# Keys and queries into the layout by heads: DMAs through DRAM in place of TensorE with ScalarE and VectorE copies

## The chip, the core and the metric

The kernel runs on one core of one Trainium2 chip. The metric is the device time of one execution in microseconds (us). The engines are TensorE (PE; its weight loads are shown as PEld), VectorE (DVE), ScalarE (ACT), GpSimd (POOL) and SyncE (SP). SP does no arithmetic here: it issues the plain DMAs (SPq in the rows). POOL issues the gathers (indirect DMAs), and does nothing else.

## The reference

A block of a model over 4 images and a text: a shifted convolution with patch embedding makes 3136 tokens of width 128 from each image, 128 text tokens are appended, and then one attention layer with 8 heads of 16 and one feed-forward layer with product keys follow.

```python
h = _L0_tok_ref(x, conv_w, conv_b, lin_w, lin_b)         # 4 x 3136 x 128
h = jnp.concatenate([h, txt], axis=1)                    # 4 x 3264 x 128
h = h + _L0_attn_ref(_layernorm(h), Wq, Wk, Wv, bq, bk, bv, Wo, bo)
h = h + _L0_ffn_ref(_layernorm(h), Wq, bq, keys, w_down_embed, w_up_embed)

# attention, 8 heads of width 16
Q = einsum('bsd,hde->bhse', x, Wq) + bq;  K = ... Wk + bk;  V = ... Wv + bv
attn = softmax(einsum('bhqe,bhke->bhqk', Q, K) / 4)
# feed-forward: per token and head the 8 best of 128 x 128 pairs of sub-keys
s, idx = top_k(sub_scores, 8); best_s, best_pos = top_k(all sums, 8)
w_down = w_down_embed[indices]; w_up = w_up_embed[indices]       # 64 rows of each per token
x = gelu(einsum('nd,nhkd->nhk', q_tok, w_down)) * softmax(best_s)
out = einsum('nhk,nhkd->nd', x, w_up)
```

## The kernel before

**Stages.** After a setup the kernel goes through 4 images. For each there is one build, in which tokens, keys and values of the whole image are made, and then 13 supertiles of 256 query rows (`Q = 256`, 52 in all). Each engine has its own program with the same stages (`schedule`); semaphores join them. Nothing reorders an engine's program: what stands behind a wait, waits too.

**The build** goes through 7 chunks of 512 tokens (`NCH`, the last has 192). For chunk c PE turns the token rows of c (L1162), runs the 12 taps of the convolution for step c + 2 (`tok`, L1125, two fp32 passes a tap; there are 7 steps, so chunks 5 and 6 have none), waits for the normed rows, turns them back (L1177), and multiplies them with the weights of the keys (L1184) and of the values (L1188, L1189). ACT takes every result out of PSUM (L531, L557, L564, L569, L572). DVE norms the rows (L752 to L765, with 15 small steps of a reciprocal root between) and splits the fp32 keys into three bf16 parts, `split` (L717 to L720), into the tile `parts`, a view of `shared`.

**The layout by heads.** Scores are a bf16 product in which a key stands as 96 rows: six slots of 16 (`KPART = (0, 0, 1, 1, 0, 2)`, which of the three parts stands in which slot), for each head apart (`kst`, shown as key_stack, 128 x 8 x 3328). The keys come out of the split with all 8 heads stacked over 128 partitions, so 16 rows of each head and part have to move to other partitions. The queries of a supertile are split in the same way (`qparts`) and laid into `qst` (query_stack, with `QPART`).

**How they get there.** PE multiplies the parts with a 0/1 matrix `selw`: `place_parts` (L1075), 4 matmuls for one head and one chunk, into bank MISC (even heads) or PV (odd heads). DVE copies even heads to `kst` (L744), ACT odd heads (L538). These 8 steps of chunk c - 1 stand between the taps of chunk c; those of the last chunk stand behind the build. For the queries of a supertile there are 4 steps of two heads (`place_q`), each copied by ACT (L602): in a row in the first supertile of an image, else among the work of heads 2, 4 and 6 of the supertile before and of head 0 of its own.

**Supertiles.** For each head PE makes rows of scores for the row maxima (`row_chunk`, L1231, 2 x 7 chunks, which DVE reduces, L878), scores (L1318), which ACT exponentiates (L637), and the weighted sum (L1280). The feed-forward part of the supertile before runs among this: DVE picks 64 table rows per token (`idx`, L985), POOL gathers them (L491, 128 gathers of 128 rows of 1 KB for a supertile, a ring of 64), DVE multiplies (L808), ACT scales (L597), PE sums (`ups`, L1211). POOL may put a gather into the ring only when `ups` has read what stood there.

**SP's program.** In the build, for each chunk: the load of an image slab for step c + 2 (L437, when the taps of the slab before it in the same buffer are through), then, when ACT has copied the token rows (`hrow_ready`), their store to DRAM (L452). In a supertile: the load of 256 token rows (L464) and two stores of results (L470).

## Time and profile before

| | us |
|---|---|
| median of 3 runs | 9310.74 (9304.22 to 9311.01) |
| the profiled execution | 9313.13 |
| its span | 9311.3 |
| PE busy | 8067.1 (87%) |
| DVE busy | 7598.0 (82%) |
| POOL busy | 6381.4 (69%) |
| ACT busy | 5709.0 (61%) |
| mean granted TensorE clock | 0.94 |

The share of busy time is a mean over stages with different limits. The chain of waits, followed back from the end, and the waits of each engine say what sets the time of a stage. The rows below are from one execution; times are from the span's start. The builds of the four images begin at about 60, 2245, 4515 and 6780 us; the rows of a build are those of the second image.

### The profile page before, as it was taken

Reading aid. Unit: us, or ns where it says so; the run is one execution under the profiler, and the core shown is the slowest. Engines: PE = TensorE matmul, PEld = TensorE weight load, DVE = VectorE, ACT = ScalarE, POOL = GpSimd, SP = SyncE. Lnnn points to the kernel's source line nnn. Section 1 sums busy time; section 2 is a strip of 40 time slices with the busy share of each in tenths; the row PEclk is TensorE's granted clock in tenths of the full one; section 3 lists DMA queues with packets and bytes.
Section 4 is the critical chain, followed back from the end, with each engine's and each line's share of the span. In section 5 each row is a group of like instructions: output and inputs, shape, how many; then the busy total and the mean of one; then the engine's idle time right before and its main releaser. Section 6 shows DMA issues by size and latency. Waiting matters only on the chain.

```text
span 9311.3 us, 203494 instructions
## 1 busy us (share of the span) xinstructions
PE 8067.1 (87%) x50772; PEld 3282.8 (35%) x50772; DVE 7598.0 (82%) x35866; ACT 5709.0 (61%) x14000; POOL 6381.4 (69%) x6660
## 2 busy tenths in 40 slices
PE   7988888889898888888888888888889888888883
PEld 3333333333333333333333333333333333333331
DVE  5888888886798888888588888888858888888873
ACT  1666666664566666666366666666636666666662
POOL 0277777776377777777457777777727777777777
PEclk8999999999899999999999999999989999999986
DMA  1133333334133333333323333333322333333332
GB/s 52 35 107 107 108 106 107 106 107 123 55 91 107 107 107 107 107 107 107 100 67 99 108 107 107 107 107 108 107 76 83 107 107 107 108 106 108 106 107 82
DMA packets 369467, 923.05 MB, mean 99 GB/s; under 512 B 112025, under 2 KB 155164, under 8 KB 368156
## 3 DMA queue, kind: packets, MB, share of 16 engines
q0 software_dynamic: 315392, 856.06, 32.3%
q1 hardware_dynamic: 52764, 52.02, 1.8%
q8 instruction: 517, 8.47, 0.4%
q14 instruction: 794, 6.50, 0.2%
HBM read 894.01 MB, written 13.63 MB: 97 GB/s over the span
## 4 chain that ended last, share of the span: by engine, by line
POOL 58%; issue 21%; PE 12%; DVE 7%; ACT 1%; DMA 1%; POOLq 0%; DVEq 0%; ACTq 0%
POOL gathered L491 58%; PE bank L1125 3%; DVE mxp L878 2%; PE bank L1075 2%; PE bank L1211 1%; PE bank L1280 1%; PE bank L1318 1%; PE bank L1231 1%; DMA gathered<-in_table,idx 1%; DVE gathered L808 1%; DVE shared L943 0%; PE bank L1240 0%; PE bank L1188 0%; DVE xd L808 0%; PE bank L1184 0%
## 5 line engine op out<-in xcount | busy, mean ns | idle before, releaser
L491 POOL DMA_INDIRECT gathered<-in_table,idx x6656 | 6381.2, 959 | 2913.5 <-issue 2047.1
L637 ACT ACTIVATE probs<-bank 128x512 f32<-128x512 f32 x5408 | 3164.7, 593 | 1983.8 <-PE bank L1318 1899.5
L878 DVE TENSOR_REDUCE mxp<-bank 128x1 f32<-128x512 f32 (+1 forms) x5824 | 3473.3, 635 | 706.7 <-PE bank L1231 633.9
L1231 PE MATMUL bank<-key_stack,query_stack 96*128 96x512 bf16 (+1 forms) x5824 | 2081.6, 378 | 638.6 <-DVE mxp L878 632.0
L597 ACT ACTIVATE gathered<-gathered,gv 128x128 f32<-128x128 f32 x6656 | 2352.9, 392 | 177.3 <-DVE gv L854 163.2
L1318 PE MATMUL bank<-query_stack,key_stack 128*128 128x256 bf16 x10816 | 2121.2, 281 | 106.0 <-issue 98.6
L1211 PE MATMUL bank<-gathered,idf 128*128 128x512 f32 x3328 | 1940.3, 668 | 208.7 <-ACT gathered L597 193.0
L808 DVE CUSTOM_DVE_ANT_0 gathered<-x2c,gathered 128x128 f32<-128x128 f32 x6656 | 1800.7, 280 | 387.4 <-DMA gathered<-in_table,idx 385.1
L1280 PE MATMUL bank<-probs,values 128*32 128x256 f32 x21632 | 1930.6, 405 | 0.7 <-ACT probs L637 0.6
L1318 PEld LDWEIGHTS bank<-query_stack,key_stack 128*128 128x128 bf16 x10816 | 865.2, 102 | 2098.1 <-issue 1740.3
L1231 PEld LDWEIGHTS bank<-key_stack,query_stack 96*128 96x128 bf16 x5824 | 581.4, 100 | 1010.9 <-DVE mxp L878 922.7
L1211 PEld LDWEIGHTS bank<-gathered,idf 128*128 128x128 f32 x3328 | 550.4, 200 | 741.9 <-ACT gathered L597 470.4
L1280 PEld LDWEIGHTS bank<-probs,values 128*32 128x32 f32 x21632 | 468.4, 110 | 820.6 <-issue 424.6
L808 DVE DVE_READ_ACCUMULATOR2_ANT xd<- 128x1 f32 x6656 | 537.1, 81 | 0.1
L938 DVE MAX8 shared<-bank 128x8 f32<-128x128 f32 x1664 | 366.7, 282 | 151.0 <-PE bank L1241 150.8
L1240 PE MATMUL bank<-w_s,shared 128*128 128x512 f32 x832 | 452.8, 626 | 0.0
L943 DVE FIND_INDEX8 shared<-shared,bank 128x8 uint32<-128x128 f32 x1664 | 451.8, 290 | 0.9 <-issue 0.9
L589 ACT ACTIVATE ge<-gz 128x16 f32<-128x16 f32 x416 | 89.3, 215 | 524.5 <-DVE gz L842 518.9
L1254 PEld LDWEIGHTS bank<-selv,o_t 128*128 128x128 f32 x1664 | 262.8, 202 | 65.6 <-issue 45.6
L615 ACT ACTIVATE o_t<-bank 128x256 f32<-128x256 f32 x416 | 159.8, 384 | 181.5 <-PE bank L1280 160.1
L1254 PE MATMUL bank<-selv,o_t 128*128 128x17 f32 x1664 | 230.4, 253 | 23.4 <-ACT query_stack L602 23.2
L608 ACT ACTIVATE query_stack<-bank 32x256 bf16<-32x256 f32 x416 | 156.9, 377 | 129.7 <-PE bank L1247 121.1
(137 smaller groups left out, 4983.1 us busy)
## 6 DMA issues: line engine op xcount, KB each, us to landing
gathered<-in_table,idx POOLq DMA_INDIRECT x6656
probs<-in_x SPq DMA_DIRECT2D x12, 1008.0 KB, 6.5
slab<-in_x SPq DMA_DIRECT2D x8, 1008.0 KB, 5.3
slab<-in_x SPq DMA_DIRECT2D x8, 952.0 KB, 5.3
hres<-h_rows SPq DMA_DIRECT2D x52, 128.0 KB
out_rows<-ostage SPq DMA_DIRECT2D x104, 64.0 KB
h_rows<-hrow SPq DMA_DIRECT2D x24, 256.0 KB, 2.4
gathered<-in_conv_w SPq DMA_DIRECT2D x1, 640.0 KB
```

The source lines that it names most:

```text
L491: pool.indirect_dma_start(gat[0:rows, (j % RING) * PAIR + k, :], None, table, bass.IndirectOffsetOnAxis(ap=idx[a][0:rows, col:col + 1], ax ...
L597: act.activation(row, row, ACT.Copy, scale=gv[:, j % 2, k:k + 1]).then_inc(row_scaled, 1)
L637: act.activation(probs[:, n % 4, :], SCORES[n % 2][:, :], ACT.Exp, scale=E ** -0.5)\
L808: dve.tensor_tensor_reduce(row, x2c[:, j // 4, :], row, 1.0, 0.0, ALU.mult, ALU.add, xd[:, j % 2, k:k + 1]).then_inc(dots_done, 1)
L878: dve.tensor_reduce(mxp[:, a, c:c + 1], ROWS[row_bank(n, h, i)][:, 0:CW[c]], AX_X, ALU.max).then_inc(r_free, 1)
L943: last = dve.max_index(i8[:, h, c, :], s8[:, h, c, :], scores[:, i * NE:(i + 1) * NE])
L1211: pe.matmul(UP[:, :].rearrange("p (q d) -> p q d", q=QUAD), idf[:, :], gat[:, s0:s0 + QUAD, D:2 * D], start=(u % 64 == 0), stop=(u % 64 == ...
L1231: pe.matmul(ROWS[row_bank(n, h, i)][:, 0:CW[c]], qst[0:SROWS, h, a * P:(a + 1) * P], kst[0:SROWS, h, c * CH:c * CH + CW[c]], start=True, s ...
L1240: pe.matmul(scores[:, :], x2t[:, a * P:(a + 1) * P], w_s[:, c4 * 512:(c4 + 1) * 512], start=True, stop=False)
L1254: last = pe.matmul(MISC[:, 17 * a:17 * a + 17], o_t[:, a * P:(a + 1) * P], selv[:, :], start=True, stop=True)
L1280: last = pe.matmul(PV[32 * (t % 4):32 * (t % 4) + 32, 0:Q], vals_sb[:, v0:v0 + 32], probs[:, n % 4, k * Q:(k + 1) * Q], start=(t < 4), sto ...
L1318: last = pe.matmul(SCORES[n % 2][:, k * Q:(k + 1) * Q], kst[:, h, t * P:(t + 1) * P], qst[:, h, :], start=True, stop=True)
```

## The change

PE's `place_parts`, the matrix `selw` (its load and its cast), the ACT and DVE copies and the semaphores around them are gone. In their place SP stores the three bf16 parts of a chunk's keys to a DRAM scratch `k_parts` (`store_keys`, one DMA), and fetches them from there into the six slots of `kst` with six DMAs, each of 16 partitions x 8 heads x 512 columns (`place_keys`). The queries go through `q_parts` in the same way: one store, then for each pair of heads six DMAs of 16 partitions x 2 heads x 256 columns (`place_queries`), 24 in a supertile. The order on SP is written out. A store waits until its parts are split; a placing waits until the store has landed (`kparts_stored`, `qparts_stored`); the row chunks on PE wait for the placing (`k_placed`, in the first supertile of an image, and `q_placed`); the next split on DVE waits for the store. SP itself waits for the last placed keys before it leaves the build, and for each pair of heads before it issues the next pair.

```diff
@@ SP, build
+                def store_keys(c):
+                    sp.wait_ge(kparts_ready, b * NCH + c + 1)
+                    if c >= 2:
+                        sp.wait_ge(k_placed[c % 2], NPART * dma_count(b, c - 2))
+                    sp.dma_start(k_dram[c % 2 * P:c % 2 * P + P, :, 0:CW[c]], parts[:, :, 0:CW[c]])\
+                        .then_inc(kparts_stored[c % 2], 16)
+                def place_keys(c):
+                    sp.wait_ge(kparts_stored[c % 2], dma_count(b, c))
+                    for r in range(NPART):
+                        by_head = k_dram[c % 2 * P:c % 2 * P + P, KPART[r], 0:CW[c]].rearrange("(h e) n -> e h n", e=E)
+                        sp.dma_start(kst[r * E:(r + 1) * E, :, c * CH:c * CH + CW[c]], by_head).then_inc(k_placed[c % 2], 16)
...
                     sp.dma_start(rows.rearrange("(t p) d -> p t d", p=P), hrow[:, c % 2, 0:CT[c], :])\
                         .then_inc(hrow_stored[c % 2], 16)
+                    if c:
+                        store_keys(c - 1)
+                    if c >= 2:
+                        place_keys(c - 2)
+                store_keys(NCH - 1)
+                place_keys(NCH - 2)
+                place_keys(NCH - 1)
...
+                sp.wait_ge(k_placed[0], NPART * dma_count(b, NCH - 1))
+                sp.wait_ge(k_placed[1], NPART * dma_count(b, NCH - 2))
@@ SP, supertile
+                def store_queries(n):
+                    sp.wait_ge(qparts_ready, n + 1)
+                    sp.dma_start(q_dram[:, :, :], qparts[:, :, :]).then_inc(qparts_stored, 16)
+                def place_queries(n, u):
+                    sp.wait_ge(qparts_stored, (n + 1) * 16)
+                    if u or not zero(n):
+                        sp.wait_ge(q_placed, (n * 4 + u) * NPART * 16)
+                    if not zero(n):
+                        sp.wait_ge(x_ready, (n - 1) * PER_X + (2 * u + 2) * XCH)
+                    for r in range(NPART):
+                        by_head = q_dram[2 * u * E:2 * (u + 1) * E, QPART[r], :].rearrange("(h e) q -> e h q", e=E)
+                        sp.dma_start(qst[r * E:(r + 1) * E, 2 * u:2 * u + 2, :], by_head).then_inc(q_placed, 16)
+                if att and not taken:
+                    store_queries(g)
+                    for u in range(4):
+                        place_queries(g, u)
+                elif att:
+                    place_queries(g, 3)
...
+                if ahead:
+                    store_queries(g + 1)
+                    place_queries(g + 1, 0)
...
+                if ahead:
+                    place_queries(g + 1, 1)
+                    place_queries(g + 1, 2)
@@ DVE, build
-                    place(c - 1, 0)
...
-                    place(c - 1, 2)
                     rsqrt(nt, step)
-                    place(c - 1, 4)
...
-                    place(c - 1, 6)
                     dve.wait_ge(kf_ready, b * NCH + c + 1)
-                    if c or not zero(b):
-                        dve.wait_ge(place_ready, (b * NCH + c) * H)
+                    if c:
+                        dve.wait_ge(kparts_stored[(c - 1) % 2], dma_count(b, c - 1))
                     split(work_f[:, 0:w], parts, w, step).then_inc(kparts_ready, 1)
@@ PE, build
-                        tok(c + 2, 0, 2)
-                        for h in range(H):
-                            place(c - 1, h)
-                            tok(c + 2, *((2 * h + 2, 2 * h + 4) if h < 2 else (h + 4, h + 5)))
+                    tok(c + 2)
...
-                for h in range(H):
-                    place(NCH - 1, h)
@@ PE, row_chunk
+                    if i == 0 and h % 2 == 0:
+                        pe.wait_ge(q_placed, (n * 4 + h // 2 + 1) * NPART * 16)
+                    if keys_of is not None and a == 0:
+                        pe.wait_ge(k_placed[c % 2], NPART * dma_count(keys_of, c))
```

On PE, chunk 1 of a build stood before as follows: L1162 turns the token rows, L1125 are taps, L1075 the placing of the chunk before.

```order
L1162 MATMUL bank<-idf,h_t 128x128 x4
L1125 MATMUL bank<-probs,w_tap 128x448 x2
L1075 MATMUL bank<-shared,selw 32x512 x4
L1125 MATMUL bank<-probs,w_tap 128x448 x2
L1075 MATMUL bank<-shared,selw 32x512 x4
L1125 MATMUL bank<-probs,w_tap 128x8x55
L1125 MATMUL bank<-probs,w_tap 128x448
L1075 MATMUL bank<-shared,selw 32x512 x4
```

It now stands like this (L1185 is the old L1162, L1158 the old L1125, L1194 the old L1177).

```order
L1185 MATMUL bank<-idf,h_t 128x128 x4
L1158 MATMUL bank<-probs,w_tap 128x448 x4
L1158 MATMUL bank<-probs,w_tap 128x8x55
L1158 MATMUL bank<-probs,w_tap 128x448
L1158 MATMUL bank<-probs,w_tap 128x8x55
L1158 MATMUL bank<-probs,w_tap 128x448
L1158 MATMUL bank<-probs,w_tap 128x8x55
L1158 MATMUL bank<-probs,w_tap 128x448
L1158 MATMUL bank<-probs,w_tap 128x8x55
L1158 MATMUL bank<-probs,w_tap 128x448
L1194 MATMUL bank<-idf,query_stack 128x128 x4
```

The 8 groups of 4 matmuls are gone from between the taps, which now follow each other.

On SP, the chunks 1 to 4 of a build stood before as follows (L437 are slab loads, L452 stores of token rows).

```order
L452 DMA h_rows<-hrow 128x4x128
L437 DMA slab<-in_x 128x2016
L452 DMA h_rows<-hrow 128x4x128
L437 DMA probs<-in_x 128x2016
L452 DMA h_rows<-hrow 128x4x128
L437 DMA slab<-in_x 128x1904
```

Now seven more DMAs stand between a store of token rows (L472) and the slab load behind it (L438) from the third chunk on.

```order
L472 DMA h_rows<-hrow 128x4x128
L448 DMA k_parts<-shared 128x1536
L438 DMA slab<-in_x 128x2016
L472 DMA h_rows<-hrow 128x4x128
L448 DMA k_parts<-shared 128x1536
L457 DMA key_stack<-k_parts 16x8x512 x6
L438 DMA probs<-in_x 128x2016
L472 DMA h_rows<-hrow 128x4x128
L448 DMA k_parts<-shared 128x1536
L457 DMA key_stack<-k_parts 16x8x512 x6
L438 DMA slab<-in_x 128x1904
```

So only the loads of steps 5 and 6 come to stand behind six placing DMAs.

On SP, the end of a build and the first supertile now read as follows (L499 stores the query parts, L513 places them, L532 loads token rows); before there was nothing but the stores of token rows and the load.

```order
L472 DMA h_rows<-hrow 128x2x128
L448 DMA k_parts<-shared 128x1536
L457 DMA key_stack<-k_parts 16x8x512 x6
L448 DMA k_parts<-shared 384x1x192
L457 DMA key_stack<-k_parts 16x8x512 x6
L457 DMA key_stack<-k_parts 16x8x192 x6
L499 DMA q_parts<-qparts 128x768
L513 DMA query_stack<-q_parts 16x2x256 x24
L532 DMA hres<-h_rows 128x2x128
```

Between the split of the last chunk's keys and the first row chunk SP thus issues one store, 12 placing DMAs, one store and 6 placing DMAs, with waits for landings between.

## Rows read from the trace of the kernel before

**Rows 1.** Waits of POOL, whole span: us in total, times, longest us.

```profile
POOL gathered L491 <- issue: 2047.1, 6621, 14.9
POOL gathered L491 <- PE bank L1211: 461.4, 33, 152.8
POOL gathered L491 <- DVE idx L985: 404.9, 2, 390.4
```

**Rows 2.** POOL's gathers in two stretches: length, busy (count), PEclk, DMA share, GB/s.

```profile
2250.00:2293.00 43.00, 32.64 (x35) 1.00 0.60 190
1500.00:1543.00 43.00, 32.64 (x35) 0.92 0.37 105
```

**Rows 3.** Timeline of PE, build of the second image: start us, us, operation.

```profile
2266.83 0.66 PE L1162 MATMUL bank<-idf,h_t 128*128 128x128 f32 x4 [0.72 <-ACT h_t L531]
...
2276.91 0.60 PE L1177 MATMUL bank<-idf,query_stack 128*128 128x128 f32 x4
...
2281.44 0.66 PE L1162 MATMUL bank<-idf,h_t 128*128 128x128 f32 x4
...
2363.99 0.66 PE L1162 MATMUL bank<-idf,h_t 128*128 128x128 f32 x4
...
2374.21 1.12 PE L1177 MATMUL bank<-idf,query_stack 128*128 128x128 f32 x4
...
2382.57 0.69 PE L1162 MATMUL bank<-idf,h_t 128*128 128x128 f32 x2 [0.45 <-ACT h_t L549]
...
2391.46 0.44 PE L1177 MATMUL bank<-idf,query_stack 128*128 128x128 f32 x2
```

**Rows 4.** Timeline of ACT and DVE, same build: token rows copied, normed rows written.

```profile
2267.63 0.60 ACT L557 ACTIVATE hrow<-bank 128x512 f32<-128x512 f32 x1 [0.86 <-PE bank L1162]
...
2273.03 1.11 DVE L765 TENSOR_SCALAR query_stack<-hrow,mv,ln 128x128 f32<-128x128 f32 x4 [0.37 <-DVE ln L732]
...
2364.82 0.60 ACT L557 ACTIVATE hrow<-bank 128x512 f32<-128x512 f32 x1
...
2383.43 0.39 ACT L557 ACTIVATE hrow<-bank 128x256 f32<-128x256 f32 x1 [0.92 <-PE bank L1162]
```

**Rows 5.** Timeline, end of that build and start of the first supertile.

```profile
2395.22 0.36 DVE L720 TENSOR_TENSOR shared<-oneh,shared 128x192 bf16<-128x192 f32 x1
...
2399.96 1.19 PE L1216 MATMUL bank<-h_t,wq_sb 128*128 128x256 f32 x2 [0.51 <-ACT key_stack L538]
...
2402.82 0.43 DVE L720 TENSOR_TENSOR qparts<-oneh,qparts 128x256 bf16<-128x256 f32 x1
...
2410.38 3.52 PE L1231 MATMUL bank<-key_stack,query_stack 96*128 96x512 bf16 x7 [0.78 <-ACT query_stack L602]
```

**Rows 6.** Timeline of SP's queue: DMAs of the setup, and two in the build.

```profile
3.16 2.00 SPq L424 DMA_DIRECT2D gathered<-in_ffn_keys_t  x1
...
7.20 0.43 SPq L424 DMA_DIRECT2D wv_sb<-in_wv  x1
7.67 0.43 SPq L424 DMA_DIRECT2D wo_sb<-in_wo  x1
...
2283.02 0.41 SPq L452 DMA_DIRECT2D h_rows<-hrow  x1
...
2283.68 0.33 SPq L437 DMA_DIRECT2D slab<-in_x  x1
```

**Rows 7.** DMA issues of the page: count, KB each, median us from issue to landing.

```profile
slab<-in_x SPq DMA_DIRECT2D x8, 1008.0 KB, 5.3
...
h_rows<-hrow SPq DMA_DIRECT2D x24, 256.0 KB, 2.4
...
h_rows<-hrow SPq DMA_DIRECT2D x4, 128.0 KB, 1.8
```

**Rows 8.** Stretches of the same build: length, PE, PEld, DVE, ACT, POOL busy, PEclk, DMA share, GB/s.

```profile
2267.00:2281.00 14.00, 13.22 (x44) 6.83 (x44) 5.48 (x29) 2.40 (x4) 10.41 (x11) 1.00 0.63 196
...
2372.00:2382.00 10.00, 8.74 (x27) 4.40 (x27) 4.28 (x10) 2.13 (x4) 0.00 (x0) 0.50 0.00 0
```

More of the change, by code:

```diff
@@ L463, in supertile @@
                         sp.wait_ge(h1_ready, g)
+                        settled(sp)
                     sp.dma_start(hres[:, :, :], h_dram[bass.ds(g * Q, Q), :].rearrange("(t p) d -> p t d", p=P))\
                         .then_inc(hres_in, 16)
+                if ahead:
+                    store_queries(g + 1)
+                    place_queries(g + 1, 0)
                 if left:
-                    for a in range(2):
-                        sp.wait_ge(out_ready, (g - 2) * 2 + a + 1)
-                        sp.dma_start(out[bass.ds((g - 2) * Q + a * P, P), :], ostage[:, a, :]).then_inc(out_stored[a], 16)
+                    store_out(0)
+                if ahead:
+                    place_queries(g + 1, 1)
+                    place_queries(g + 1, 2)
+                if left:
+                    store_out(1)
             schedule(sp, setup, build, supertile)
@@ L532, in tok @@
                                    bias=cols[:, 2:3]).then_inc(tok_copied, 1)
-                def place(c):
-                    for h in range(1, H, 2):
-                        act.wait_ge(place_ready, (b * NCH + c) * H + h + 1)
-                        act.activation(kst[0:SROWS, h, c * CH:c * CH + CW[c]], PV[0:SROWS, 0:CW[c]], ACT.Copy)\
-                            .then_inc(place_act, 1)
                 if zero(b):
@@ L622, in supertile @@
                 if att and not taken:
-                    for u in range(4):
-                        place_q(g, u)
                     place_max(g, 0)
@@ L1068, in _ @@
         def _(pe):
-            def place_parts(ps, c0, parts, w, h, pattern):
-                for j in range(len(pattern) // 2):
-                    a, b = pattern[2 * j:2 * j + 2]
-                    picks = [(E, a)] if a == b else [(2 * E, a), (0, b)]
-                    for i, (at, part) in enumerate(picks):
-                        last = pe.matmul(ps[32 * j:32 * j + 32, c0:c0 + w], selw[:, h, at:at + 2 * E], parts[:, part, 0:w],
-                                         start=(i == 0), stop=(i == len(picks) - 1))
-                return last
+            image = [0]
             def setup():
@@ L1129, in tok @@
                         last.then_inc(tok_ready, 1)
-                def place(c, h):
-                    if h == 0:
-                        pe.wait_ge(kparts_ready, b * NCH + c + 1)
-                        pe.wait_ge(v_copied, b * (NCH + 1) + (c + 1 if c < NCH - 1 else NCH + 1))
-                    elif h >= 2:
-                        pe.wait_ge(place_dve if h % 2 == 0 else place_act, (b * NCH + c) * 4 + h // 2)
-                    last = place_parts(MISC if h % 2 == 0 else PV, 0, parts, CW[c], h, KPART)
-                    last.then_inc(place_ready, 1)
+                image[0] = b
                 if zero(b):
@@ L1286, in supertile @@
                     project(g, s)
-                    pe.wait_ge(qparts_ready, g + 1)
-                    for u in range(4):
-                        place_q(g, u)
-                        pe.wait_ge(qp_act, g * 4 + u + 1)
                     for i in range(2 * NCH):
-                        row_chunk(g, 0, i)
+                        row_chunk(g, 0, i, image[0])
                     turn_max(g, 0)
@@ L1299, in supertile @@
                         pe.wait_ge(max_placed, g * H + h + 1)
-                    if att and ahead and h == H - 1:
-                        pe.wait_ge(qp_act, (g + 1) * 4 + 3)
                     j, f = ups_of(h, g - 1)
```

100 lines of the change are left out of this document (44 added, 56 removed).

## The prediction

> **What bounds the kernel now.** I read the waits of POOL first, because POOL has the largest share of the chain that ended last. POOL is busy for 6381.4 us; add its 2047.1 us of "issue" (0.31 us between one gather and the next), 461.4 us in which it waited for `ups` on PE, and 404.9 us for the first table indices [rows 1], and 9294.8 of the 9311.3 us of the span are told. So POOL never waits for anything else. One gather takes its turn after the other; PE, DVE and ACT have slack behind it, however busy they look. The reader should see that time can be won in only two places: before the first gather (390 us: setup, the first build, the first supertile and part of the second), and in the waits for PE. Of these, 33 make 461.4 us and the longest is 152.8 [rows 1]: nearly all of it is three waits of about 150 us, one for each change of image. There the build runs on PE, the ring of 64 gathers fills up, and POOL stands until `ups` of the new image's first head frees a place. A build that is d us shorter therefore brings POOL's next gather d us forward, in each of the four images; the work of the other supertiles is hidden behind POOL.
>
> Second comes what bounds a build. In chunk 0, which has taps but no placing, PE goes from L1162 at 2266.83 to the next L1162 at 2281.44: 14.61 us. Chunks 1 to 4, with placing, run from 2281.44 to 2363.99: 82.55 us, 20.64 each [rows 3]. PE is busy nearly without a gap in chunk 0 [rows 8], so PE is the bound of these chunks, and chunk 0 is a picture of the changed chunk. Chunks 5 and 6 have no taps; there PE waits for DVE's norm.
>
> **The change part by part.** *Chunks 1 to 4.* The 32 placing matmuls of a chunk go. What is left on PE is the stream of chunk 0: 4 x 14.61 = 58.44, so 82.55 - 58.44 = **24.1 us** go in a build. What could be late next is DVE's norm: in chunk 0 the token rows are copied at 2268.23 and normed at 2274.14, 5.9 us later [rows 4], while PE is through with the taps and turns at 2276.91 [rows 3]. That is 2.8 us of slack, and DVE loses its four copies as well.
>
> *Chunk 5.* Rows copied at 2365.42; with 5.9 us for the norm [rows 4] PE could turn at 2371.3, before at 2374.21 [rows 3]: **2.9 us** go. *Chunk 6.* Copied at 2383.82 [rows 4], plus at most 5.9 (it has half the rows) 2389.7, before 2391.46 [rows 3]: at least 1.7 us go; I take **2.3**.
>
> *The end of the build.* Before, the split ends at 2395.58, eight placings follow, the projection of the queries starts at 2399.96, their split ends at 2403.25, four placings follow, and the first row chunk starts at 2410.38 [rows 5]: 14.8 us from the split to the row chunk. After the change PE projects at once, and the query parts are ready 3.3 us later [rows 5], long before SP can take them. The path is now SP's: one store (0.65 with its wake-up, as the 0.66 between two DMAs in the build), 12 placing DMAs, a landing, the store of the queries, its landing, 6 placing DMAs, a landing. No DMA of 16 partitions is in the trace. For the issue I take the 0.47 us between two starts in the setup [rows 6], since those also follow each other without a wait; for a landing 2.0 us, between the 1.8 of 128 KB and the 2.4 of 256 KB [rows 7], all three being small transfers. Sum: 0.65 + 18 x 0.47 + 3 x 2.0 = 15.1 us, against 14.8: a **loss of 0.3**. From both sides: with 0.40 an issue and 1.8 a landing 13.3 (a gain of 1.5), with 0.66 and 2.4 19.7 (a loss of 4.9). The landing of the last keys' store is hidden by the six placings of chunk 5 that stand between. Behind SP's waits stand the load of token rows for the residual and the placing of later pairs of heads: heads 2 and 3 are wanted by PE late in head 0, more than 10 us on, and each further pair costs SP one issue of six and one landing, about 5 us.
>
> *SP inside the build.* This is the place where a moved instruction can hurt. A slab load stands behind the store of token rows; from the third chunk on there are seven DMAs more ahead of it. It goes out at 0.66 + 7 x 0.47 = 4.0 us after the token rows are copied, before at 0.66 [rows 6], and lands 5.3 us later [rows 7], at 9.3. Its taps start behind the next chunk's L1162, at 14.61 - 1 = 13.6 after that copy: 4.3 us to spare. But it queues behind 768 KB of placed keys and 384 KB of parts. From 256 KB in 2.4 and 1008 KB in 5.3 us [rows 7] comes 3.9 ns a KB, or 4.4 us for these: just hidden. I cost it at nothing, with up to 5 us for each of two loads (steps 5 and 6 alone) if the short runs to 16 partitions move at half that pace.
>
> *Supertiles.* Four placings of queries with their ACT copies leave each supertile; 25 DMAs come. POOL hides both: I cost them at nothing, also in the first supertile of the first image, where a few us could be won. DVE's next query split waits for a store that is a whole supertile old. The load and cast of `selw` in the setup: nothing.
>
> *Sum.* 24.1 + 2.9 + 2.3 - 0.3 = 29.0 us a build, four builds: 116. The profiled execution took 9313.13, so 9197 is its counterpart; the median lies 2.4 below it, so **9194 us**.
>
> **A rule against the change.** The taps and the end of a build run at different clocks: the granted clock is 1.00 (2.4 GHz) in chunk 0, where PE had been busy throughout, and 0.50 (1.2 GHz) from 2372 to 2382, after PE had waited for DVE; L1177 takes 0.60 us in the one and 1.12 in the other [rows 3, 8]. With the placing gone PE waits more in chunks 5 and 6; but it is at the low level there already, so nothing is added. The Trainium skill (TensorE: Matmul & The Clock Gate, HAM oscillation — how this bites in real kernels) says that gaps in PE's work send the clock down, and so that taking matmuls away can cost; by it the sum would be that of rival C. Chunk 0, which is the changed stream at full clock, speaks against it here.
>
> **The rivals.** *A, late slabs.* The loads of steps 5 and 6 come 5 us late, as above, in all four builds: 40 us of the gain are lost, 9234. For it: 1.1 MB queued ahead, in short runs. Against it: the sum above leaves them hidden.
>
> *S, slower: SP as the bound.* One DMA of the setup, `in_ffn_keys_t` in many short runs, held SP for 2.00 us [rows 6]. If each placing DMA does that, the end of a build grows by 18 x 1.53 = 27.5 us, and the slab loads go out at 0.66 + 0.47 + 6 x 2.0 = 13.1, land at 18.4 and are 4.8 late, twice: 9.6. Then a build loses 27.5 + 9.6 - 29 = 8 us, four lose 32: 9343. It turns into a loss from about 1.75 us a DMA. Against it: that one stood behind four loads of 0.5 MB; the rest took 0.33 to 0.43. The Trainium skill (DMA: Bandwidth & Descriptors, Rules for kernel authors) advises to merge small transfers, since under 64 KB most is overhead. The placings of queries are 16 KB each, and by that rule the end of the build would go the way of S; no run here shows it.
>
> *P, slower: POOL's pace.* If 25 DMAs a supertile slow the gathers in proportion to the bytes (0.59 MB beside 16.4 MB, 3.6% of 8428 us), 300 us come on top: 9500. Against it: POOL does 35 gathers in 43 us with 32.64 us busy both beside the slab loads at 190 GB/s and in a plain supertile at 105 [rows 2].
>
> *C, slower: the clock.* If chunks 1 to 4 fell to 1.2 GHz, each would take up to 2 x 14.61 = 29.2 in place of 20.64: 34 us more in a build in place of 24 less: 9428.
>
> *N, no change.* The changed kernel doesn't do what it says: the first row chunk waits for keys or queries so long that the gain of the chunks is given back. That is the far end of the tail with the late slabs of A: 29 - 4.6 - 10 = 14 left at the bounds named, so it takes landings of 7 us in place of 2; then 9310.
>
> **How the numbers follow.** Forecast 0.72, A 0.14, N 0.05, S 0.05, P 0.02, C 0.02. The forecast's own range goes from 9170 (the tail's gain of 1.5, the uncredited place work of the first image and 2 us more a build) to 9215 (the tail's loss of 4.9). The range that should hold the time 8 times in 10 takes in A: 9168 to 9245. About 0.2% is what a measurement here can tell from no change, 19 us. Faster by more than that: forecast and A, with some of N: 0.87; within: 0.05; slower: 0.08.
>
> **What would show it.** In the profile after: chunks 1 to 4 of a build at 14.6 us from one turning of token rows to the next (20.64 before), with the granted clock at 1.00; POOL's three waits for `ups` at about 120 us and its first gather near 362; about 15 us from the last split of keys to the first row chunk; SP's placing DMAs about 0.5 us apart; POOL's gathers at the same pace. Wrong would be: a wait of the taps for a slab (A), placing DMAs 1.5 us or more apart (S), gathers more than 1.27 us apart on average (P), taps at the low clock (C).

## The result, and the profile after

The changed kernel takes 9185.04 us (median of 4 runs, 9182.74 to 9190.36) beside 9307.48 (9300.93 to 9311.01) of the kernel before on the same chip: ratio 0.9868, 95% interval 0.9856 to 0.9880. That is 122 us less, where 116 were forecast. The profiled execution took 9184.36 us, its span is 9182.5.

First the waits of POOL in the changed kernel, whole span (us in total, times, longest us); they answer to [rows 1].

```profile
POOL gathered L564 <- issue: 2046.7, 6628, 13.6
POOL gathered L564 <- PE bank L1227: 375.5, 26, 124.2
POOL gathered L564 <- DVE idx L1026: 373.6, 2, 360.3
```

The wait for PE fell from 461.4 to 375.5 us, the first gather comes at 360.3 in place of 390.4, and "issue" stayed. The three long waits, one for each change of image, were 147.0, 152.4 and 152.8 us; they are 121.4, 122.9 and 124.2 now. Together with the first gather that is 25.7 + 29.5 + 28.6 + 30.1 = 113.9 of the 128.8 us by which the two spans differ. Here is the first of the three, in the timeline of POOL (start, us, operation, and in brackets the idle time before it and what ended it).

```profile
2381.71 0.94 POOL L564 DMA_INDIRECT gathered<-in_table,idx  x1 [121.36 <-PE bank L1227]
```

Next the busy time of the engines (us, share of the span, instructions).

```profile
PE 7854.7 (86%) x47380; PEld 3217.3 (35%) x47380; DVE 7532.2 (82%) x35753; ACT 5558.6 (61%) x13680; POOL 6370.4 (69%) x6660
```

PE lost 212.4 us, DVE 65.8, ACT 150.4. POOL, which was to stay as it was, lost 11.0; more on that below.

The build of the second image, timeline of PE, answers to [rows 3] (L1185 is the old L1162, L1194 the old L1177, L1245 the old L1231).

```profile
2233.73 0.66 PE L1185 MATMUL bank<-idf,h_t 128*128 128x128 f32 x4 [0.72 <-ACT h_t L604]
...
2243.81 0.60 PE L1194 MATMUL bank<-idf,query_stack 128*128 128x128 f32 x4
...
2248.34 0.66 PE L1185 MATMUL bank<-idf,h_t 128*128 128x128 f32 x4
...
2306.59 0.66 PE L1185 MATMUL bank<-idf,h_t 128*128 128x128 f32 x4
...
2313.66 1.12 PE L1194 MATMUL bank<-idf,query_stack 128*128 128x128 f32 x4 [6.41 <-DVE query_stack L805]
...
2321.85 0.69 PE L1185 MATMUL bank<-idf,h_t 128*128 128x128 f32 x2 [0.45 <-ACT h_t L615]
...
2327.69 0.69 PE L1194 MATMUL bank<-idf,query_stack 128*128 128x128 f32 x2 [5.14 <-DVE query_stack L805]
...
2350.14 3.52 PE L1245 MATMUL bank<-key_stack,query_stack 96*128 96x512 bf16 x7 [17.04 <-DMA query_stack<-q_parts]
```

Chunk 0 takes 14.61 us as before. Chunks 1 to 4 now take 58.25 us (2248.34 to 2306.59), 14.6 each, in place of 82.55. Chunk 5 takes 15.26 in place of 18.58; in chunk 6 PE turns the normed rows 5.84 us after the token rows, before 8.89. The last row shows the price: PE waits 17.04 us for the placed queries. From the first turning of token rows to the first row chunk the build takes 116.41 us, before 143.55 [rows 3, 5]. Over the four builds this stretch went from 141.4, 143.6, 144.2 and 143.6 to 114.9, 116.4, 116.0 and 116.1: 109.4 us in all.

What PE waits for there is SP's queue. Its timeline at the end of that build:

```profile
2332.96 0.55 SPq L448 DMA_DIRECT2D k_parts<-shared  x1
2333.71 5.72 SPq L457 DMA_DIRECT2D key_stack<-k_parts  x12
2343.90 0.34 SPq L499 DMA_DIRECT2D q_parts<-qparts  x1
2346.10 15.88 SPq L513 DMA_DIRECT2D query_stack<-q_parts  x24
```

The last keys are split at 2331.85. The 12 placing DMAs go out in 5.72 us, 0.48 apart. The store of the queries waits for the last placed keys and goes out at 2343.90, 4.5 us after the last of the twelve; the placed queries arrive at 2350.1. From the split to the row chunk it takes 18.3 us, before 14.8.

The DMA issues of the page (count, KB each, median us from issue to landing) answer to [rows 7].

```profile
key_stack<-k_parts SPq DMA_DIRECT2D x144, 128.0 KB, 4.9
...
k_parts<-shared SPq DMA_DIRECT2D x24, 384.0 KB, 3.0
slab<-in_x SPq DMA_DIRECT2D x8, 1008.0 KB, 5.5
slab<-in_x SPq DMA_DIRECT2D x8, 952.0 KB, 6.2
```

A placing of 128 KB, six of which go out in a row, needs 4.9 us to land; a store of token rows of the same size, alone, needed 1.8 [rows 7].

Last, stretches of the changed kernel: length, then busy time and count of PE, PEld, DVE, ACT and POOL, PEclk, DMA share, GB/s.

```profile
2248.00:2306.00 58.00, 54.90 (x184) 28.79 (x183) 28.43 (x125) 11.98 (x20) 9.57 (x10) 1.00 0.70 164
2313.00:2322.00 9.00, 7.20 (x20) 4.12 (x21) 2.84 (x7) 2.05 (x4) 0.00 (x0) 0.50 0.46 49
2333.00:2350.00 17.00, 0.10 (x1) 0.00 (x0) 1.92 (x5) 0.00 (x0) 0.00 (x0) 0.50 0.58 90
2360.00:2380.00 20.00, 19.64 (x111) 7.52 (x110) 15.65 (x62) 14.25 (x35) 0.00 (x0) 0.77 0.04 13
...
1500.00:1543.00 43.00, 39.01 (x229) 15.43 (x227) 34.84 (x166) 26.33 (x65) 32.64 (x35) 0.92 0.39 111
```

Chunks 1 to 4 keep the full clock (1.00, 2.4 GHz) with PE busy for 54.90 of 58 us. POOL does 35 gathers in 43 us with 32.64 us busy in a plain supertile, as in [rows 2]. The second and third row are at 1.2 GHz, as in [rows 8]; the fourth is spoken of below.

### The profile page after: what moved, and what is told of

Its sections match the earlier page's. It is cut to its first block, busy times and chain, and to the rows that moved or that the text cites. A ratio compares the mean times of both kernels' runs of the same rounds, so it can differ in the third digit from the quotient of the medians.

```text
span 9182.5 us, 198835 instructions
## 1 busy us (share of the span) xinstructions
PE 7854.7 (86%) x47380; PEld 3217.3 (35%) x47380; DVE 7532.2 (82%) x35753; ACT 5558.6 (61%) x13680; POOL 6370.4 (69%) x6660
## 4 chain that ended last, share of the span: by engine, by line
POOL 62%; issue 22%; PE 8%; DVE 4%; DMA 1%; SPq 0%; ACT 0%; POOLq 0%; DVEq 0%; ACTq 0%
POOL gathered L564 62%; PE bank L1158 2%; DVE mxp L919 1%; PE bank L1294 1%; PE bank L1227 1%; PE bank L1325 1%; PE bank L1245 1%; DMA gathered<-in_table,idx 1%; DMA key_stack<-k_parts 0%; DVE gathered L847 0%; PE bank L1206 0%; SPq L457 0%; PE bank L1200 0%; DVE xd L847 0%; DVE shared L984 0%
## 5 line engine op out<-in xcount | busy, mean ns | idle before, releaser
L1245 PE MATMUL bank<-key_stack,query_stack 96*128 96x512 bf16 (+1 forms) x5824 | 2107.5, 382 | 768.3 <-DVE mxp L919 695.3
L1325 PE MATMUL bank<-query_stack,key_stack 128*128 128x256 bf16 x10816 | 2143.0, 284 | 99.7 <-issue 91.5
L1227 PE MATMUL bank<-gathered,idf 128*128 128x512 f32 x3328 | 1961.6, 675 | 185.6 <-ACT gathered L660 169.9
L1294 PE MATMUL bank<-probs,values 128*32 128x256 f32 x21632 | 1969.1, 409 | 50.8 <-issue 50.1
L1245 PEld LDWEIGHTS bank<-key_stack,query_stack 96*128 96x128 bf16 x5824 | 587.8, 101 | 1158.8 <-DVE mxp L919 996.7
L1227 PEld LDWEIGHTS bank<-gathered,idf 128*128 128x128 f32 x3328 | 562.8, 203 | 717.5 <-ACT gathered L660 433.1
```

The source lines that it names most:

```text
L1227: pe.matmul(UP[:, :].rearrange("p (q d) -> p q d", q=QUAD), idf[:, :], gat[:, s0:s0 + QUAD, D:2 * D], start=(u % 64 == 0), stop=(u % 64 == ...
L1245: pe.matmul(ROWS[row_bank(n, h, i)][:, 0:CW[c]], qst[0:SROWS, h, a * P:(a + 1) * P], kst[0:SROWS, h, c * CH:c * CH + CW[c]], start=True, s ...
L1294: last = pe.matmul(PV[32 * (t % 4):32 * (t % 4) + 32, 0:Q], vals_sb[:, v0:v0 + 32], probs[:, n % 4, k * Q:(k + 1) * Q], start=(t < 4), sto ...
L1325: last = pe.matmul(SCORES[n % 2][:, k * Q:(k + 1) * Q], kst[:, h, t * P:(t + 1) * P], qst[:, h, :], start=True, stop=True)
```

## The experiments

The theory: a build is bound by PE, then by SP's chain at its end, and POOL's next gather comes as much earlier as the build gets shorter; what leaves or enters the supertiles costs nothing. The rivals: a supertile's PE work, or SP's DMAs beside the gathers, count too; the late slabs take part of the gain. Times on different chips are compared by their ratio to the kernel before, run beside them (9312.38 us in the first four runs, 9318.34 in the next two, 9314.31 in the last four). The lines of code are those of the changed kernel.

**Keys alone (keys_only).** Keys go by DMA as in the changed kernel; queries are laid out by PE and ACT as in the kernel before.

```diff
-                if att and not taken:
-                    store_queries(g)
-                    for u in range(4):
-                        place_queries(g, u)
...
+                    for u in range(4):
+                        place_q(g, u)
+                        pe.wait_ge(qp_act, g * 4 + u + 1)
```

> Keys go through DRAM as in the changed kernel; the queries are placed by PE and ACT as before. My theory: the whole gain comes from the builds, and the queries' part of the change gives nothing in the supertiles. Then chunks 1 to 4 stay at 14.6 us, and the end of a build gets shorter than in the changed kernel, since the queries no longer stand behind the keys on SP: 3.3 us for the projection and the split, 7.1 for four placings on PE, so about 10.5 us from the last split to the first row chunk in place of 17.3. Four builds: 27 us less, and about 2 us more in the first image's first supertile: 9160. Rival: the placings taken out of the supertiles are part of the gain; then this is slower than the changed kernel's 9185, up to 9245 if they are half of it.

Measured: 9180.68 us, ratio 0.9862 (0.9845 to 0.9878). Waits of POOL, and the first row chunk of the second image in PE's timeline:

```profile
POOL gathered L525 <- DVE idx L999: 373.6, 2, 358.9
POOL gathered L525 <- PE bank L1210: 355.7, 37, 117.0
```

```profile
2343.88 3.19 PE L1232 MATMUL bank<-key_stack,query_stack 96*128 96x512 bf16 x6 [0.88 <-DMA key_stack<-k_parts]
```

The stalls are shorter still than in the changed kernel (112.0, 117.0, 116.4), and the stretch from first turning to first row chunk sums to 433.6 us over four builds in place of 463.4. So the chain of queries on SP costs 7.5 us at the end of each build, 30 in all. (The 17.3 us that the expectation has from the last split to the first row chunk are 18.3 by the rows above.) But by the ratios the time is only some 5 us less, which is within the intervals. Most of the rest stands in two places of the trace: the first gather comes hardly earlier (358.9 beside 360.3), and POOL is busy for 6387.6 us in place of 6370.4.

**Queries alone (queries_only).** The reverse: keys by PE, DVE and ACT as before, queries by DMA.

```diff
-                    if c:
-                        store_keys(c - 1)
-                    if c >= 2:
-                        place_keys(c - 2)
...
+                        for h in range(H):
+                            place(c - 1, h)
+                            tok(c + 2, *((2 * h + 2, 2 * h + 4) if h < 2 else (h + 4, h + 5)))
```

> Keys are placed by PE, DVE and ACT as before; only the queries go through DRAM. My theory: supertiles run at POOL's pace, so taking four placings with their copies out of each gives nothing there; in the first supertile of an image one store, one landing, six placings and a landing (about 7.7 us) stand in place of four placings on PE (7.1): 9307 within 10, no change from before. Rival: PE or ACT bounds the supertiles; 4 placings of about 1 us in each of 52 are up to 200 us: 9110 to 9250.

Measured: 9292.63 us, ratio 0.9978 (0.9968 to 0.9988): 20 us faster, where no change was expected.

```profile
POOL gathered L537 <- PE bank L1246: 464.5, 34, 154.8
POOL gathered L537 <- DVE idx L1020: 400.7, 2, 387.4
```

The stalls are 147.2, 154.8 and 153.0 us, close to those of the kernel before, so the builds gave nothing. The 20 us must come from the supertiles, the only other place where the code differs. In the profiled executions the span is 16.0 us shorter: POOL is busy for 6370.0 us (6381.4 before), which is 11.4 of them, and the first gather comes 3.0 us earlier; POOL's waits for PE are no shorter. PE is 79.0 us less busy (7988.1), although the placings that are gone took 151.7 us: the mean granted clock of the run is 0.933 beside 0.940, and the row chunks alone, unchanged, take 2113.6 us beside 2081.6. The two parts together thus make up the whole: keys give what the builds give, queries lose some 30 us at the ends of the builds and win about 20 elsewhere.

**More PE work in the supertiles (pe_supertile).** The second half of the row chunks of odd heads is made twice.

```diff
-                    pe.matmul(ROWS[row_bank(n, h, i)][:, 0:CW[c]], qst[0:SROWS, h, a * P:(a + 1) * P], kst[0:SROWS, h, c * CH:c * CH + CW[c]],
-                              start=True, stop=True).then_inc(r_ready, 1)
+                    for last in range(1 if a and h % 2 else 0, -1, -1):
+                        row = pe.matmul(ROWS[row_bank(n, h, i)][:, 0:CW[c]], qst[0:SROWS, h, a * P:(a + 1) * P],
+                                        kst[0:SROWS, h, c * CH:c * CH + CW[c]], start=True, stop=True)
+                    row.then_inc(r_ready, 1)
```

> The changed kernel, with each second half of the row chunks of odd heads multiplied twice into the same bank: 28 more matmuls a supertile, about 5.5 us of PE, 287 us over 52. My theory (POOL bounds the supertiles): only the first image's first two supertiles and the first head of an image pay, 8 to 14 us: 9193 to 9199. Rival (PE bounds them): 9185 + 287 = 9472.

Measured: 9218.39 us, ratio 0.9902 (0.9886 to 0.9919), 32 us above the changed kernel by the ratios.

```profile
POOL gathered L564 <- PE bank L1227: 393.8, 40, 124.3
POOL gathered L564 <- DVE idx L1026: 367.8, 1, 367.8
```

```profile
PE 7991.2 (87%) x48836; PEld 3319.0 (36%) x48836; DVE 7550.6 (82%) x35753; ACT 5594.2 (61%) x13680; POOL 6386.3 (69%) x6660
```

The time is 32 us longer. The line with the 1456 added matmuls is 239 us busier, here in the changed kernel and then in this run:

```profile
L1245 PE MATMUL bank<-key_stack,query_stack 96*128 96x512 bf16 (+1 forms) x5824 | 2107.5, 382 | 768.3 <-DVE mxp L919 695.3
L1246 PE MATMUL bank<-key_stack,query_stack 96*128 96x512 bf16 (+1 forms) x7280 | 2346.6, 374 | 693.1 <-DVE mxp L919 622.2
```

PE as a whole is only 136.5 us busier, since its other matmuls ran shorter (those of `ups`, L1227, 664 ns each in place of 675) at a mean granted clock of 0.942 beside 0.925. So of the matmul time added about seven eighths are hidden, and one eighth is not. Theory and rival had put it at nothing and at all of it. It shows as 18.3 us more waiting for PE (the long stalls are unchanged; there are more small waits), 7.5 us at the first gather and 15.9 us of POOL's busy time; against that, 13.3 us of the second wait for indices are gone. "Hidden behind POOL" holds for most of a supertile's PE work, not for all. In size queries_only fits, with 20 us won for 151.7 us of placings gone. But there the gain doesn't stand in POOL's waits for PE, and ACT's copies went with the placings, so that PE's time is its cause is not shown.

**More PE work in the build (pe_build).** The product that makes the keys is made three times.

```diff
-                    pe.matmul(MISC[:, 0:w], wk_sb[:, :], h_t[:, c * CH:c * CH + w], start=True, stop=True).then_inc(k_ready, 1)
+                    for _ in range(3):
+                        last = pe.matmul(MISC[:, 0:w], wk_sb[:, :], h_t[:, c * CH:c * CH + w], start=True, stop=True)
+                    last.then_inc(k_ready, 1)
```

> The changed kernel, with the product of the keys made three times into the same bank in each chunk: 0.96 us for each more in chunks 0 to 4, 1.84 in chunk 5, 0.77 in chunk 6, so 14.8 us a build, 59 us in all. My theory: PE's time in a build is paid in full by POOL, in all four images: 9185 + 59 = 9244. Rival: the ring of gathers or the slab loads cover it: 9185 to 9200.

Measured: 9241.05 us, ratio 0.9926 (0.9910 to 0.9943).

```profile
POOL gathered L564 <- PE bank L1229: 411.9, 44, 133.7
POOL gathered L564 <- DVE idx L1026: 384.8, 2, 371.6
```

The product of the keys takes 51.9 us more (86.7 beside 34.8), and the time is 54 us longer by the ratios. From first turning to first row chunk the four builds take 505.5 us in place of 463.4, 42.1 more. The stalls are 132.5, 133.7 and 133.2, each 9 to 11 us longer, and the first gather comes 11.3 later: 42 us as well. What PE adds to the length of a build goes into POOL's waits in full, in a supertile about an eighth of it shows: that is the theory, with one size corrected. (Of the rest, 15 us are POOL's busy time again, 6385.1.)

**Another order on SP (early_tail, early_tail_2).** At the end of a build the keys of chunk 5 are placed before the last chunk is stored, and the store and first placing of queries go ahead of the last placing of keys. Nothing is added or left out.

```diff
-                store_keys(NCH - 1)
                 place_keys(NCH - 2)
+                store_keys(NCH - 1)
+                store_queries(b * SUP)
+                place_queries(b * SUP, 0)
                 place_keys(NCH - 1)
```

> The changed kernel, with another order on SP at the end of a build: the keys of chunk 5 are placed while SP waits for the last split, then the last keys are stored, the queries stored and their first two heads placed, and only then the keys of chunk 6 placed. The prediction gave 2.0 us to the landing of the last keys; the trace of the changed kernel shows some 4.5 us from the last placing DMA to the store of the queries, and 17.3 us from the last split to the first row chunk. My theory: the queries wait for keys they don't need; about 7 us a build can be had, 28 in all: 9157. Rival: the placing DMAs fill the queues themselves, so that the queries land late in any order; then 0 to 10 us: 9175 to 9185.

Measured: 9175.65 us, ratio 0.9844 (0.9830 to 0.9857). SP's timeline, end of the second build, and its first row chunk on PE:

```profile
2325.75 5.64 SPq L480 DMA_DIRECT2D key_stack<-k_parts  x12
2334.58 0.55 SPq L471 DMA_DIRECT2D k_parts<-shared  x1
2336.38 0.34 SPq L434 DMA_DIRECT2D q_parts<-qparts  x1
2341.45 2.64 SPq L448 DMA_DIRECT2D query_stack<-q_parts  x6
2344.29 2.67 SPq L480 DMA_DIRECT2D key_stack<-k_parts  x6
```

```profile
2345.59 3.52 PE L1246 MATMUL bank<-key_stack,query_stack 96*128 96x512 bf16 x7 [11.68 <-DMA query_stack<-q_parts]
```

The stretch from first turning to first row chunk sums to 444.3 us over four builds, 19.1 less than in the changed kernel, about 4.8 a build in place of the 7 that the theory had. The landings took the rest: the store of queries goes out at 2336.38, and its six placings only at 2341.45. In this order it lands in 4.7 us, and the last store of keys in 6.1 (2.2 in the changed kernel), with 12 placings just ahead of them on the queue. The DMA issues of 2225 to 2375 us of this run:

```profile
key_stack<-k_parts SPq DMA_DIRECT2D x6, 48.0 KB, 2.0
q_parts<-qparts SPq DMA_DIRECT2D x1, 192.0 KB, 4.7
k_parts<-shared SPq DMA_DIRECT2D x1, 144.0 KB, 6.1
```

The first row has the placings of the last keys, 48 KB each. Here those of 128 KB have landed before they go out, and only six of 16 KB stand just ahead. In the changed kernel six of these go out just ahead of them, and in the same window it has:

```profile
key_stack<-k_parts SPq DMA_DIRECT2D x6, 48.0 KB, 4.9
```

The DMAs are the same, the queue ahead of them is not. Over all four builds the 24 placings of 48 KB land 3.4 to 5.3 us after their issue in the changed kernel, and 1.8 to 2.1 here.

> The earlier order on SP at the end of a build once more, for a ranking on one chip. Theory: 15 to 22 us below the changed kernel, as the sum of its shorter stalls (17 us) and its first ratio (0.9844) said. Rival: its first ratio was luck of the chip, and the two are within 8 us.

Measured: 9171.73 us, ratio 0.9847 (0.9833 to 0.9860), 19.5 us below the changed kernel on the same chip. The gain of the order holds.

**Slabs later (late_slab).** A copy of 1008 KB from DRAM to DRAM, read by nobody, goes out ahead of the slab loads of steps 5 and 6.

```diff
+                    if c + 2 >= 5 and c + 2 < NTOKSTEP:
+                        sp.dma_start(other[bass.ds(b, 1), c - 3, :, :].rearrange("b p n -> (b p) n"),
+                                     x[bass.ds(b, 1), :, 0:18, :].rearrange("b c r w -> (b c) (r w)")).then_inc(other_in, 16)
```

> The changed kernel, with a copy of 1 MB from DRAM to DRAM put on SP's queue ahead of the slab loads of steps 5 and 6. It computes nothing that is used. In the changed kernel these two loads land 7.8 and 9.1 us after their issue, with 1.5 and 0.2 us to spare before their taps. My theory: the cover is used up; each load comes some 3 us or more later with the copy ahead, so two chunks of each build grow by 2 to 5 us, 16 to 40 in all: 9200 to 9225. Rival: the queue has room left, and nothing moves: 9185.

Measured: 9211.78 us, ratio 0.9882 (0.9867 to 0.9897), 13 us above the changed kernel by the ratios; the intervals overlap, so that the trace has to decide. PE's timeline of the second build, chunks 2 to 5:

```profile
2270.06 0.66 PE L1191 MATMUL bank<-idf,h_t 128*128 128x128 f32 x4
...
2284.67 0.66 PE L1191 MATMUL bank<-idf,h_t 128*128 128x128 f32 x4
...
2300.03 0.66 PE L1191 MATMUL bank<-idf,h_t 128*128 128x128 f32 x4
...
2316.08 0.66 PE L1191 MATMUL bank<-idf,h_t 128*128 128x128 f32 x4
```

Chunk 2 still takes 14.61 us; chunks 3 and 4, whose taps read the delayed slabs, take 15.36 and 16.05. Over the four builds the stretch up to the first row chunk grows by 12.6 us; POOL's first gather and its three long stalls show 9.2 of them. So a slab can become the bound, as rival A said, and in the changed kernel it does not: its chunks 1 to 4 take 14.6 us each. But it is near. There the load of step 6 goes out at 2283.36 and lands 9.1 us later, at 2292.5; its taps begin behind the turning that stands from 2292.18 to 2292.84: 0.4 us to spare. For step 5 (out at 2268.73, 7.8 us) it is 1.7.

**More DMAs beside the gathers (twice_q).** Behind each placing of queries of all but an image's first supertile stands a second DMA of 14 KB, from the images to a scratch.

```diff
+                        if taken or n is not g:
+                            at = (u * NPART + r) * E
+                            sp.dma_start(other[bass.ds(n, 1), at:at + E, :, :].rearrange("g e h q -> (g e) h q"),
+                                         x[0:1, 0:E, 2 * u:2 * u + 2, :].rearrange("g e h q -> (g e) h q"))\
+                                .then_inc(other_in, 16)
```

> The changed kernel with a second DMA behind each placing of queries in all but the first supertile of an image: 24 more a supertile, each 16 channels x 2 x 112 fp32 (14 KB) from the input images to a DRAM scratch that nobody reads. Theory: POOL's gathers do not mind SP's DMAs, and SP has time: within 10 us of the changed kernel, gathers at 35 in 43 us. Rival P (the gathers pay for SP's DMAs): if 25 DMAs of a supertile had cost the pace anything, 24 more cost it again; 0.3% of POOL's 8428 us would show as 25 us, the full share by bytes as 200 to 300 us.

Measured: 9194.03 us, ratio 0.9870 (0.9855 to 0.9886), 2.9 us above the changed kernel on the same chip. Waits of POOL:

```profile
POOL gathered L572 <- PE bank L1235: 375.4, 27, 124.2
POOL gathered L572 <- DVE idx L1034: 373.6, 2, 360.3
```

1152 more DMAs changed no wait. POOL's busy time is 13 us more (6382.2 beside 6369.0), which the time doesn't show. Each ratio is good to about 15 us, so an effect on the pace of that size is not excluded, one of 25 us hardly fits. Rival P falls at the sizes it was given.

**The changed kernel again (after_2).** No edit.

> The changed kernel once more, beside the three kernels below on one chip. It is to tell whether POOL's busy time, 6370.4 us in the first profile of it and 6383 to 6388 us in four of the experiments built on it, belongs to the kernel or to the chip and the execution. If to the kernel: 6367 to 6373 us again. If to the chip and the execution: anywhere from 6365 to 6390 us, and the ratio to the kernel before stays at 0.9868 within 0.0012.

Measured: 9191.18 us, ratio 0.9868 (0.9853 to 0.9883). POOL is busy for 6369.0 us (6370.4 in the first profile), the wait for PE is 376.4 us, the first gather at 360.0. So POOL's busy time repeats to 1.4 us here, and to 3.4 in the two profiles of early_tail: it goes with the kernel, as far as two repeats can tell. It lies at 6369 to 6372 us in the changed kernel, in queries_only and in the next run, and at 6380 to 6388 in the kernel before and all others. Two things differ. The number of the 6656 gathers that take over 980 ns is 785 in the kernel before, 730 and 718 in the changed kernel, and 797 in keys_only; and the middle length is 946 ns in these, but 949 in early_tail and late_slab, and 3 ns on every gather would be 20 us. Work in the supertiles alone doesn't explain it, as early_tail, late_slab and pe_build differ from the changed kernel in the build only and have 6380 to 6388. Many of the long ones have one thing in common: in the changed kernel 276 gathers overlap in time with the second product into `oneh` on DVE (L1020), and of these 79% take over 980 ns, of all others 8%; in every other run it is 73 to 82% and 8 to 9%. That is a coincidence in time and no experiment. What makes a gather long, and why some kernels have more of it, is left open.

**Both parts at their best (mixed).** Keys by DMA; queries by DMA as well, but in the first supertile of each image by PE and ACT, where SP's chain is on the path.

```diff
                     store_queries(g)
-                    for u in range(4):
-                        place_queries(g, u)
...
+                    pe.wait_ge(qparts_ready, g + 1)
+                    for u in range(4):
+                        for i in range(2):
+                            last = place_parts(MISC, i * Q, qparts, Q, 2 * u + i, QPART)
+                        last.then_inc(q_first, 1)
+                        pe.wait_ge(q_placed, (g * 4 + u + 1) * NPART * 16)
```

> Keys by DMA; queries by DMA too, but for the first supertile of each image, where PE and ACT lay them out as in the kernel before. Theory (the terms add up): the end of the build is that of the run with keys alone (POOL's three waits of 112 to 117 us, first gather at 359 us), and the supertiles give what the run with queries alone gave, 20 us. So about 20 us below the run with keys alone: ratio 0.984 to 0.9845, some 9162 to 9170 us. Rival: what the run with queries alone gave was not from the supertiles; then the ratio is that of keys alone, 0.986, 9181 us.

Measured: 9167.25 us, ratio 0.9842 (0.9829 to 0.9856), the fastest of all, 24 us below the changed kernel on the same chip.

```profile
POOL gathered L565 <- DVE idx L1036: 367.8, 2, 354.6
POOL gathered L565 <- PE bank L1247: 354.7, 31, 116.9
```

The stalls are those of keys_only (113.0, 116.3, 116.9), the busy time of POOL that of the changed kernel (6371.7). The two terms add up as expected; by the ratios this is 19 us below keys_only, at the edge of what the intervals tell. Of the 22.4 us between the two profiled spans 15.9 are POOL's busy time and 5.8 the wait for the first indices.

## Why the prediction was right, point by point

**The bound.** Right: POOL's gathers, with four breaks that the builds make. 113.9 of 128.8 us of the spans' difference lie in the first gather and the three stalls, and pe_build shows that what lengthens a build goes into POOL's waits in full.

**Chunks 1 to 4.** Forecast 24.1 us a build, measured 24.3. Chunk 0 was a true picture: the clock stayed at 1.00, and DVE's norm did not come late. Rival C did not happen.

**Chunks 5 and 6.** Forecast 2.9 and 2.3, measured 3.3 and 3.05. PE waits for DVE in both, as said.

**The end of the build.** Forecast a loss of 0.3 with an end at 4.9, measured 3.5. The step that failed is "for a landing 2.0 us ... all three being small transfers": for the last keys it was 4.5, counted from the end of their last issue. The 2.0 us fit the DMA itself; what the sum left out is the queue ahead of it. early_tail shows that these placings of 48 KB do land in 2.0 us when the six of 128 KB don't stand just ahead of them. A second, smaller step is the start: the first placing went out 1.9 us after the split (2331.85 to 2333.71), where the sum had 0.65 for the store. The rest was sized well: 0.48 an issue (0.47 assumed), 2.2 us for the store of the queries, and 4.0 in place of 4.8 for their first six placings. keys_only, early_tail and mixed all show the chain: without queries in it the build is 7.5 us shorter, in another order 4.8.

**The clock.** The prediction looked only at chunks 5 and 6. In the second image the start behind the build is slow after the change: the granted clock is 0.77 from 2360 to 2380, in the same place before it was 0.93, and from the first row chunk to POOL's next gather it takes 31.57 us (2350.14 to 2381.71), before 29.86 (2410.38 to 2440.24). But one image is not enough. The kernel before has the same slow start in its fourth image, where PE waits for no placing DMAs (second and fourth image):

```profile
2420.00:2440.00 20.00, 18.89 (x119) 7.80 (x119) 16.83 (x72) 14.96 (x37) 0.00 (x0) 0.93 0.01 2
6957.00:6977.00 20.00, 19.64 (x111) 7.46 (x110) 15.71 (x62) 14.19 (x34) 0.00 (x0) 0.77 0.00 1
```

There the way to the next gather is 31.7 us, in its other two images 29.86. The changed kernel has 29.86 in the third and fourth image, and 29.86 in all three in after_2. So the slow start comes and goes, and the change doesn't bring it. The Trainium skill (TensorE: Matmul & The Clock Gate, HAM oscillation — how this bites in real kernels) describes a clock that falls in waits for DMAs between bursts of matmuls; this trace agrees for the wait itself, where the granted clock is 0.50 (2333 to 2350), but it shows no loss behind it that the kernel before doesn't have too.

**SP inside the build.** Right, by less than it seemed: "just hidden" came out as 1.7 and 0.4 us to spare. late_slab shows that rival A's mechanism is real and was not reached. Rival S is refuted: the placing DMAs hold SP for 0.48 us each, not 2. (The reasons that the prediction gave against S were misread: ahead of the DMA of 2.00 us stood three loads of 0.5 to 0.6 MB and one of 1 KB, and others of the setup held SP for up to 1.00 us, that of `wq_sb`.) The Trainium skill (DMA: Bandwidth & Descriptors, Rules for kernel authors) advises to merge transfers under 64 KB. In the supertiles 1152 more DMAs of 14 KB cost nothing that could be told from the noise; where SP's chain is on the path, at the end of a build, their issues and landings cost 7.5 us each time, as mixed and keys_only show.

**The supertiles.** "POOL hides both: I cost them at nothing" is the second step that failed, in the other direction. queries_only wins 20 us (ratio 0.9978, interval below 1). pe_supertile shows that PE's work there is not hidden in full: 32 us of 239. But the 20 us that were won stand for the most part in POOL's own busy time (11.4 of 16.0 us between the profiled spans), and that differs by 10 to 17 us also between kernels whose edits are in the build (early_tail, late_slab, pe_build). So that the term isn't nothing is shown; by what way the placings of queries reach the time stays open.

**The sum.** Near the time, and in part by luck, because errors of opposite sign nearly cancel. By the second image's rows the ends of the builds lost 3.2 x 4 = 13 us more than the sum had, and chunks 1 to 6 gave (0.2 + 0.4 + 0.75) x 4 = 5 more: 108, and the four builds did get 109.4 us shorter. The other 13 of the 122 us measured are no part of the forecast. In the profiles 11.0 us stand in POOL's busy time, and queries_only puts the supertiles at some 20.

## What to carry to other kernels

When an engine's work is handed to DMAs, look for the first place where the consumer has nothing else to do: there the DMA's issue and landing are on the path, and the old way may be the better one for that one stage, as mixed shows. Take the landing from a row with the same queue ahead, not only with the same KB: the same placing landed in 4.9 us behind larger ones and in 2.0 without them. Test "hidden" by adding work of the same kind: about an eighth of it came through here. And look at every image before a difference between two traces is put down to the change: the slow start was in both kernels, only in different images.

## What the hardware showed that was not expected

A placing of 128 KB to 16 partitions, one of six in a row, lands in 4.9 us at the median, where 128 KB of token rows from 128 partitions took 1.8. How much of this is the queue and how much the few partitions, these rows don't tell; for the placings of 48 KB the queue explains it (4.9 and 2.0 us). In chunks 1 to 4 the DMA engines are busy for 0.70 of the time at 164 GB/s; in chunk 0 of the kernel before it was 0.63 at 196 [rows 8]: less data for more engine time. The packet records of the trace say the same: 120 ns for a packet of 1 KB of placed keys, 27 ns for one of 512 B of token rows. Slab rows of 8064 B took 384 ns on average over the run in place of 364, and the slab loads of the page 5.5 and 6.2 us in place of 5.3. What the gathers would do beside the placings of keys, no run shows, since in none do the two overlap: in the second build POOL's last gather before its stall ends at 2260.3, and the first placing goes out at 2265.64. Beside the placings of queries they kept their pace, with 35 in 43 us as before.
